# Neighbour sort of a two-layer graph kernel: masks and counts moved into the preparation, zero fills in eight pieces, ranks counted for four tiles at a time

## The chip, the cores and the metric

One NeuronCore of a Trainium2 chip runs the whole program. The metric is the time of one execution on the device in microseconds. Engines are named as in the profile: PE (TensorE), DVE (VectorE), ACT (ScalarE), POOL (GpSimd), and SP (SyncE), which only issues transfers.

## The reference

```python
edge_index = jnp.stack([src, dst])
x = _layernorm(x + _L0_gnn_ref(x, src, dst, edge_weight, L0_gnn_W1, L0_gnn_W2), axis=-1)
x = _layernorm(x + _L1_gnn_ref(x, edge_attr_64, L1_gnn_Wq, ..., edge_index), axis=-1)

def _L0_gnn_ref(embeddings, edge_row, edge_col, edge_val, W1, W2):
    gathered = embeddings[edge_col] * edge_val[:, None]
    relevant = jax.ops.segment_sum(gathered, edge_row, num_segments=N_NODES)
    non_interactive = relevant @ W1
    interactive = relevant * embeddings @ W2
    return non_interactive + interactive
```

There are 12500 nodes of 128 numbers and 412500 edges (each drawn edge in both directions and a loop a node), sorted by `dst`. The first layer is called with `edge_row = src` and `edge_col = dst`: rows of `x` are taken by the sorted index, weighted, and summed by the unsorted one. The second layer is attention over the same edges with edge features. All is float32.

## The kernel before

The program is a row of stages: `prepare`, `neighbours`, `nodes_one`, then attention and output. Only `prepare` and `neighbours` are edited.

Edges are cut into tiles of 128; `T` = 3232 tiles, eight tiles (`G`) are a group, so 404 groups (`NG`). Groups fall into four portions of `PG` = 101. The weighted rows must be summed by `src`, which is unsorted, so `neighbours` does a sort by buckets in DRAM. A bucket is 128 nodes; there are 98 (`BUCKETS`).

*Preparation* (`prepare`, L171 to L343) loads the edge lists, makes marks of first and last edges, turns them on PE, and stores tables. The block closes when its stores have landed.

*Counting.* `hi_col` is the bucket of each edge and `lo_col` its place in it (L564 to L569). Before a portion, DVE counts its edges in each bucket, one instruction a bucket over 808 tiles' columns (`count`, L577); for portion 0 all 98 stand ahead of everything, later ones go two a group. `plan` (L580) turns the counts into first rows.

*First half, a group* (`main`). SP loads `rel_bc` and eight windows of 128 rows of `x`, as the edges are sorted by `dst` (`load_edges`, L503). DVE makes a one-hot of `rel_bc` (`pick_of`), PE multiplies it with the window (`expand`, L762) and ACT drains it with the edge's weight into `msg` (`drain`, L836). Beside it each edge's row in DRAM is found: PE keeps for each bucket a running rank in `rank_ps`; `read` (L747) adds what lies in the tile ahead, DVE picks the edge's bucket from it (`position`, L628, two tiles at a time), then `settle` (L754) adds the rest, so PE and DVE take turns four times a group. `rows_of` (L638) turns ranks into row numbers, and POOL scatters the 128 messages of each tile with one indirect transfer (L911) into `msg_rows[p]`. `row` and `msg` have two slots; a slot is free when all eight scatters of two groups ago have landed (`scattered`).

*Second half, a pass* (`second`, `c`). A pass reads back nine tiles (`PASS`) of sorted messages (`load_back`, L517), DVE makes a one-hot of the place in the bucket (`place_of_rows`, L645, 128x1152), PE sums each three tiles into a window (`window`, L775), and DVE adds the window to `rel_acc` (`keep_window`, L656). Passes run `LAG` = PG + 1 groups behind: step g does the first half of group g and pass g - LAG. `back` and `place` have two slots. Rows that no message fills must be zero: eight indirect pads a portion (L898, POOL) and one fill of the last 102 tiles (`TAILS`; `fill_tail`, L851, issued by ACT at `plan_at(q)`, which is group 50, 151 and 252 for portions 1 to 3). `portion_whole` (L543) holds SP at the first pass of a portion until its scatters, pads and fill have landed.

Each engine's order is written by hand in its `body`; `march` cuts the steps at given groups, where hooks (plans, fills, pads, offsets) are called. On DVE the order of a step is `place_of_rows(c)`, `position(s, 0)`, masks and picks of the next group, `position(s, 1)`, `rows_of(s, 0)`, first sum, `position(s, 2)`, pick, second sum, counts, `position(s, 3)`, `rows_of(s, 1)`, third sum.

## Time and profile before

| | us |
|---|---|
| three runs | 10262.82, 10278.03 (median), 10294.21 |
| the profiled execution | 10279.39 |
| its span, first to last instruction | 10277.8 |
| `prepare` ends, `neighbours` begins | 137.7 |
| first scatter, last scatter | 317.3, 4949.1 |
| `neighbours` ends | 5563.3 |

Over the span PE is busy 7285.3 us (71%), DVE 6138.6 (60%), ACT 2848.9 (28%), POOL 6716.2 (65%). A busy time is a mean over stages that have different limits, so a stage is read by itself: which engine is busy there, and which wait ends last. Idle time of an engine that is not the limit costs nothing. Times of matmuls are modelled, and the spans of POOL are rough.

### The profile page before, as it was taken

The page shows a single profiled execution, that of the slowest core. Times are in us where ns is not written, and L with a number is a line of the kernel's source. Part 1 is how long each engine was busy: PE and PEld are TensorE (multiplying, and loading weights), DVE is VectorE, ACT ScalarE, POOL GpSimd, SP SyncE. Part 2 cuts the span into 40 slices and gives each one's busy share as a digit, 9 for nine tenths or more (in the row PEclk, how much of TensorE's full clock was granted, in tenths as well). Part 3 has the DMA queues.
Part 4 walks back from the last instruction along what each step waited for, and adds up shares of the span by engine and source line. Part 5 has one row for each costly group of instructions (what it writes and reads, how often), then busy time and mean ns, then how long its engine had stood idle before and what let it go on. Part 6 is the DMA issues. An engine that isn't in the chain of part 4 may idle for free. (4 is left out here: it accounts for less than half of the span.)

```text
span 10277.8 us, 225302 instructions
## 1 busy us (share of the span) xinstructions
PE 7285.3 (71%) x53790; PEld 5940.9 (58%) x53791; DVE 6138.6 (60%) x19338; ACT 2848.9 (28%) x7000; POOL 6716.2 (65%) x6616
## 2 busy tenths in 40 slices
PE   0354556566665666666666688888888888888887
PEld 0343446556564656666555466666666666666665
DVE  6353348655775556556445666666666666666665
ACT  1121222122221222222000244444344444444443
POOL 0576777677776777777100477777777777777771
PEclk5556668777787878778778899999999999999996
DMA  8555456666666666666433577777777777777772
GB/s 100 154 133 159 131 144 183 178 196 180 168 178 185 178 167 184 176 176 179 109 99 108 174 209 208 207 208 208 205 208 207 209 208 209 208 209 206 207 210 68
DMA packets 2425936, 1806.23 MB, mean 176 GB/s; under 512 B 814096, under 2 KB 2167762, under 8 KB 2418930
## 3 DMA queue, kind: packets, MB, share of 16 engines
q1 hardware_dynamic: 1709316, 965.47, 35.8%
q0 software_dynamic: 285632, 699.58, 23.2%
q10 hardware_dynamic: 430895, 140.08, 5.7%
q8 instruction: 40, 0.66, 0.0%
q14 instruction: 53, 0.43, 0.0%
HBM read 1494.68 MB, written 343.52 MB: 179 GB/s over the span
## 5 line engine op out<-in xcount | busy, mean ns | idle before, releaser
L911 POOL DMA_INDIRECT msg_rows<-nb_msg,nb_row x3232 | 3340.9, 1034 | 1317.2 <-issue 981.2
L1508 POOL DMA_INDIRECT kv<-kv_rows,edge_words x3232 | 3253.9, 1007 | 991.4 <-issue 961.4
L745 PE MATMUL rank_ps<-nb_onehot,nb_ones_b 128*128 128x98 bf16 x3232 | 721.2, 246 | 1531.5 <-DVE nb_pos_junk L634 896.5
L745 PEld LDWEIGHTS rank_ps<-nb_onehot,nb_ones_b 128*128 128x128 bf16 x3232 | 362.3, 116 | 1747.4 <-DVE nb_pos_junk L634 1030.4
L789 PE MATMUL win_ps<-nb_place,nb_back 128*128 128x128 f32 x7272 | 1305.4, 329 | 0.0
L789 PEld LDWEIGHTS win_ps<-nb_place,nb_back 128*128 128x128 f32 x7272 | 1292.9, 245 | 11.2
L770 PE MATMUL exp_ps<-nb_x_win,nb_pick 128*128 128x128 f32 x6464 | 1208.7, 349 | 107.6 <-DMA nb_x_win<-in_x 107.6
L770 PEld LDWEIGHTS exp_ps<-nb_x_win,nb_pick 128*128 128x128 f32 x6464 | 1126.2, 262 | 108.9 <-issue 108.8
L843 ACT ACTIVATE nb_msg<-exp_ps,w_col 128x128 f32<-128x128 f32 x3232 | 901.7, 377 | 1028.2 <-PE exp_ps L770 1018.9
L1543 PE MATMUL ring_ps<-pick,q_win 128*128 128x128 f32 x6464 | 972.2, 296 | 220.9 <-DVE pick L1671 193.9
L1906 ACT ACTIVATE acc<-out_ps 128x1022 f32 x808 | 823.9, 1020 | 1079.0 <-DVE acc L1789 668.0
L1543 PEld LDWEIGHTS ring_ps<-pick,q_win 128*128 128x128 f32 x6464 | 820.4, 199 | 461.6 <-DVE pick L1671 218.3
L1608 PE MATMUL out_ps<-put,kv 128*128 128x128 f32 x6464 | 951.9, 291 | 123.0 <-ACT acc L1906 113.6
L1678 DVE TENSOR_TENSOR prod<-ke_ps,q_edge 128x512 f32<-128x512 f32 x808 | 556.8, 689 | 770.0 <-PE ke_ps L1559 504.2
L634 DVE SCALAR_TENSOR_TENSOR nb_pos_junk<-rank_ps,nb_onehot 128x98 f32<-128x98 f32 x3232 | 705.2, 256 | 488.5 <-PE rank_ps L745 471.8
L1608 PEld LDWEIGHTS out_ps<-put,kv 128*128 128x128 f32 x6464 | 797.7, 194 | 267.3 <-ACT acc L1906 214.5
L661 DVE TENSOR_TENSOR rel_acc<-rel_acc,win_ps 128x384 f32 x1212 | 670.2, 553 | 436.7 <-PE win_ps L789 385.2
L838 ACT ACTIVATE nb_msg<-nb_lo_col 128x8 f32 (+1 forms) x404 | 87.5, 217 | 2767.2 <-DMA msg_rows<-nb_msg,nb_row 2673.9
L783 PE MATMUL win_ps<-nb_blank_b 128*128 128x384 bf16 x1212 | 485.0, 400 | 421.8 <-DVE nb_place L649 421.0
L643 DVE CAST nb_row<-nb_pos 128x4 int32<-128x4 f32 x808 | 158.5, 196 | 996.1 <-DMA msg_rows<-nb_msg,nb_row 967.9
L1876 ACT ACTIVATE q_edge<-ring_ps 128x512 f32<-128x512 f32 x808 | 484.2, 599 | 841.7 <-PE ring_ps L1543 824.1
L649 DVE TENSOR_TENSOR nb_place<-iota_n,nb_back 128x1152 f32<-128x1152 f32 x404 | 547.9, 1356 | 192.6 <-DMA nb_back<-msg_rows 183.0
(220 smaller groups left out, 10747.5 us busy)
## 6 DMA issues: line engine op xcount, KB each, us to landing
nb_back<-msg_rows SPq DMA_DIRECT2D x404, 580.5 KB
nb_x_win<-in_x SPq DMA_DIRECT2D x3232, 64.0 KB
q_win<-q_rows SPq DMA_DIRECT2D x3232, 64.0 KB
nb_rel_bc<-rel_x SPq DMA_DIRECT2D x404, 256.0 KB
rel<-rel_flat SPq DMA_DIRECT2D x202, 512.0 KB
attr<-in_edge_attr ACTq DMA_DIRECT2D x804, 128.0 KB
msg_rows<-nb_msg,nb_row POOLq DMA_INDIRECT x3232
kv<-kv_rows,edge_words POOLq DMA_INDIRECT x3232
```

Of the source, the lines that this page charges most:

```text
L634: nc.vector.scalar_tensor_tensor(out=pos_junk[:, i], in0=rank_ps[:, i, :], scalar=1.0, in1=onehot[:, b, j, :], op0=ALU.mult, op1=ALU.mult, ...
L661: nc.vector.tensor_tensor(here, here, win_ps[i], ALU.add).then_inc(kept, 1)
L745: return nc.tensor.matmul(to, lhs, hot_cols, start=False, stop=True, skip_group_check=True)
L770: mm = nc.tensor.matmul(exp_ps[k][:, i, :], pick[:, b, j * P:(j + 1) * P], x_win[:, b, j, :], start=True, stop=True)
L789: mm = nc.tensor.matmul(win_ps[i][:, columns[t]], back[:, b, j, 0:D], place[:, b, j, :], start=False, stop=True, skip_group_check=True)
L843: last = nc.scalar.activation(msg[:, b, j, 0:D], exp_ps[k][:, i, :], ACT.Copy, scale=w_col[:, bass.ds(s.g * G + j, 1)])
L911: pool.indirect_dma_start(out=msg_rows[p], out_offset=bass.IndirectOffsetOnAxis(ap=row[:, b, j:j + 1], axis=0), in_=msg[:, b, j, :], in_of ...
L1508: pool.indirect_dma_start(out=kv[:, 2 * i + u, j, :], out_offset=None, in_=kv_rows, in_offset=bass.IndirectOffsetOnAxis(ap=edge_words[:, i ...
L1543: mm = nc.tensor.matmul(to[:, s, :], q_win[:, u, k % 2 * S + s, :], pick[:, k % 2, s, :], start=True, stop=True)
L1608: nc.tensor.matmul(out_ps[:, 0, columns[s]], msg[:, s, :], put[:, k % 2, s, :], start=(s == 0), stop=True, skip_group_check=True)
L1678: nc.vector.tensor_tensor(prod[:, k % 2], ke_ps[k % 2][:], q_edge[:, k % 2], ALU.mult).then_inc(prod_ready[k], 1)
L1906: nc.scalar.activation(acc[:, :, bass.ds(first + 1, SP - 1)], out_ps[:, :, 1:SP], ACT.Copy).then_inc(out_kept[k], 1)
```

## The change

1. `bins`, `hi_col`, `lo_col` and the 98 counts of portion 0 are made by DVE at the end of `prepare`; the constants of `neighbours` are nine, not thirteen, and ACT's zeroing of `rel_acc` waits for none of them.
2. The fill of a portion's last tiles is issued in eight pieces, one a group, from group 4 for portion 0 and from `plan_at(q) + 8` for the others.
3. `LAG` is PG + 3.
4. `rank_ps` holds four tiles; `read`, `position` and `settle` work on four, twice a group. `pos_junk` is bf16 with four slots.
5. `scattered` is kept for each half of a slot, and rows and messages wait for their half. `load_back` is three transfers, each behind the window that frees its part.
6. `place_of_rows` is made for the next pass, after the first sum, and `first_place` makes the first one. PE's `expand(s, 0)` stands ahead of `settle(s, 0)`.

The core of the diff; left out are declarations, semaphore counts that follow from these, and the hooks' lists:

```diff
+                nc.vector.tensor_scalar(bins[:], iota_n[:, 0:BUCKETS], float(P), None, ALU.mult).then_inc(const_done, 1)
+                nc.vector.tensor_scalar(hi_wide, src_col[:, 0:T], -(P - 1) / 2.0, TO_128, ALU.add, ALU.add
+                                        ).then_inc(const_done, 1)
+                dve.wait_ge(const_done, 5)
+                nc.vector.tensor_scalar(hi_col[:], hi_wide, -TO_128, None, ALU.add).then_inc(const_done, 1)
+                dve.wait_ge(const_done, 6)
+                nc.vector.tensor_tensor(lo_col[:], src_col[:, 0:T], hi_col[:], ALU.subtract)
+                for k in range(BUCKETS):
+                    wait(dve, counted, k - 1)
+                    nc.vector.tensor_scalar(cnt_junk[:, k % 2], hi_col[:, 0:PT], bins[:, k:k + 1], None,
+                                            ALU.is_equal, ALU.add, accum_out=cnt[:, k:k + 1]).then_inc(counted, 1)
...
+    LAG = PG + 3
...
+        pos_junk = sb("pos_junk", [P, 4, BUCKETS], BF16)
...
+        rank_ps = rank_bank[:, 0:4 * BUCKETS].rearrange("p (i k) -> p i k", i=4)
...
+        def tail_at(q, i):
+            return 4 + i if q == 0 else plan_at(q) + 8 + i
...
-                    wait(sp, win_done, 3 * (c.g - 1))
-                    sp.dma_start(back[:, b], msg_rows[p][bass.ds((c.g - p * PG) * (PASS * P), PASS * P), :]
-                                 .rearrange("(t p) w -> p t w", p=P)).then_inc(back_in[b], 16)
+                    for i in range(3):
+                        if c.has_from(2):
+                            wait(sp, win_done, 3 * (c.g - 2) + i + 1)
+                        at = (c.g - p * PG) * (PASS * P) + i * (3 * P)
+                        sp.dma_start(back[:, b, 3 * i:3 * i + 3], msg_rows[p][bass.ds(at, 3 * P), :]
+                                     .rearrange("(t p) w -> p t w", p=P)).then_inc(back_in[b], 16)
...
                 def rows_of(s, h):
                     b = s.slot
                     dve.wait_ge(pos_done, s.g * G + 4 * (h + 1))
-                    if h == 0:
-                        wait(dve, scattered[b], (s.uses - 1) * 16 * G)
+                    wait(dve, scattered[b][h], (s.uses - 1) * 64)
...
                     if second:
-                        place_of_rows(c)
                         base = load_bases(c, p)
                     if main:
                         position(s, 0)
+                        rows_of(s, 0)
                     if more:
                         hot_of(ahead)
+                    if second:
+                        keep_window(c, 0, base[0])
+                        if not isinstance(s.u, int) or s.lo + s.k < ALL - 1:
+                            place_of_rows(c.plus(1))
+                    if more:
                         pick_of(ahead, 0)
                     if main:
                         position(s, 1)
-                        rows_of(s, 0)
+                        rows_of(s, 1)
                     if second:
-                        keep_window(c, 0, base[0])
-                    if main:
-                        position(s, 2)
+                        keep_window(c, 1, base[1])
                     if more:
                         pick_of(ahead, 1)
-                    if second:
-                        keep_window(c, 1, base[1])
                     if counting is not None:
                         for i in range(2):
                             at = s.g * 2 + (i - 2 * ((counting - 1) * PG + 1))
                             count(counting, bass.ds(at, 1), i, at + BUCKETS * counting)
-                    if main:
-                        position(s, 3)
-                        rows_of(s, 1)
                     if second:
                         keep_window(c, 2, base[2])
...
-                for k in range(BUCKETS):
-                    count(0, slice(k, k + 1), k % 2, k)
+                def first_place():
+                    dve.wait_ge(msg_ready, 2)
+                    place_of_rows(Turn(0, 0, 0))
...
                 def read(s, a):
-                    b = s.slot
+                    four = onehot[:, s.slot, 4 * a:4 * a + 4, :]
                     if a == 0:
                         pe.wait_ge(hot, s.g + 1)
-                    pair = onehot[:, b, 2 * a:2 * a + 2, :]
-                    rank(ones_b[:], rank_ps[:, 1, :], pair[:, 0, :])
-                    rank(below_b[:], rank_ps, pair).then_inc(read_done, 1)
+                    for i in range(3):
+                        rank(ones_b[:], rank_ps[:, i + 1:4, :], four[:, i:i + 1, :].to_broadcast([P, 3 - i, BUCKETS]))
+                    rank(below_b[:], rank_ps, four).then_inc(read_done, 1)
 
                 def settle(s, a):
-                    b = s.slot
-                    pair = onehot[:, b, 2 * a:2 * a + 2, :]
-                    pe.wait_ge(pos_done, s.g * G + 2 * (a + 1))
-                    rank(ones_b[:], rank_ps[:, 0, :], pair[:, 1, :])
-                    rank(from_b[:], rank_ps, pair)
+                    four = onehot[:, s.slot, 4 * a:4 * a + 4, :]
+                    pe.wait_ge(pos_done, s.g * G + 4 * (a + 1))
+                    for i in range(1, 4):
+                        rank(ones_b[:], rank_ps[:, 0:i, :], four[:, i:i + 1, :].to_broadcast([P, i, BUCKETS]))
+                    rank(from_b[:], rank_ps, four)
...
                         window(c, 0)
                     if main:
+                        expand(s, 0)
                         settle(s, 0)
                         read(s, 1)
-                        expand(s, 0)
-                        settle(s, 1)
-                        read(s, 2)
                     if second:
                         window(c, 1)
                     if main:
                         expand(s, 1)
-                        settle(s, 2)
-                        read(s, 3)
+                        settle(s, 1)
                     if second:
                         window(c, 2)
-                    if main:
-                        settle(s, 3)
...
-                    if k == 0:
-                        wait(act, scattered[b], (s.uses - 1) * 16 * G)
-                        nc.scalar.activation(msg[:, b, :, D:D + 1],
-                                             lo_col[:, bass.ds(s.g * G, G)].rearrange("p (j a) -> p j a", a=1), ACT.Copy)
+                    wait(act, scattered[b][k], (s.uses - 1) * 64)
+                    nc.scalar.activation(msg[:, b, 4 * k:4 * k + 4, D:D + 1],
+                                         lo_col[:, bass.ds(s.g * G + 4 * k, 4)].rearrange("p (j a) -> p j a", a=1), ACT.Copy)
...
-                def fill_tail(q):
+                def fill_tail(q, i):
                     def act_on():
-                        wait(act, tail_filled, 16 * q)
-                        act.wait_ge(plan_dve, PLAN_DVE * q + 3)
+                        if i == 0:
+                            wait(act, tail_filled, 128 * q)
+                            act.wait_ge(plan_dve, PLAN_DVE * q + 3)
                         at = act.value_load(tail_row[0:1, q:q + 1], min_val=P, max_val=(PT + BUCKETS) * P)
                         act.dma_start(msg_rows[q][bass.ds(at, TAILS * P), :]
-                                      .rearrange("(t a r) w -> t a (r w)", a=8, r=ROWS16),
-                                      zeros[0:TAILS, :].rearrange("t (a x) -> t a x", a=1)
-                                      .to_broadcast([TAILS, 8, ROWS16 * MW])).then_inc(tail_filled, 16)
+                                      .rearrange("(t a r) w -> t a (r w)", a=8, r=ROWS16)[:, i, :],
+                                      zeros[0:TAILS, :]).then_inc(tail_filled, 16)
```

## Rows read from the trace of the kernel before

**Rows 1.** Busy time by stretch; columns as in the first line.
```profile
core 0: us, PE busy (x) PEld busy (x) DVE busy (x) ACT busy (x) POOL busy (x), PEclk, DMA share, GB/s
...
3850.00:4940.00 1090.00, 735.20 (x5209) 666.01 (x5210) 647.69 (x2450) 236.85 (x882) 823.28 (x785) 0.80 0.64 178
4950.00:5560.00 610.00, 389.75 (x2110) 358.48 (x2111) 297.28 (x402) 0.00 (x0) 0.05 (x1) 0.76 0.38 99
600.00:880.00 280.00, 144.99 (x812) 117.62 (x812) 144.87 (x635) 58.88 (x225) 210.69 (x214) 0.60 0.53 139
...
5563.00:10277.00 4714.00, 4018.94 (x32260) 3026.03 (x32260) 2989.93 (x8362) 1841.61 (x3260) 3330.06 (x3338) 0.95 0.71 197
```

**Rows 2.** POOL's timeline: start, us, instruction, idle before and its releaser.
```profile
715.63 0.96 POOL L911 DMA_INDIRECT msg_rows<-nb_msg,nb_row  x1 [0.30 <-DVE nb_row L643]
716.90 1.46 POOL L911 DMA_INDIRECT msg_rows<-nb_msg,nb_row  x1 [0.30 <-issue]
```

**Rows 3.** DVE's timeline from the preparation to the counts.
```profile
137.66 1.84 DVE L556 TENSOR_SCALAR nb_bins<-iota_n 128x98 f32<-128x98 f32 x1 [54.60 <-PEq L215]
...
144.70 3.53 DVE L569 TENSOR_TENSOR nb_lo_col<-src_col,nb_hi_col 128x3232 f32<-128x3232 f32 x1
...
148.88 1.05 DVE L577 TENSOR_SCALAR_CACHE_REDUCE nb_cnt_junk<-nb_hi_col,nb_bins 128x808 bf16<-128x808 bf16 x1
...
207.39 1.05 DVE L577 TENSOR_SCALAR_CACHE_REDUCE nb_cnt_junk<-nb_hi_col,nb_bins 128x808 bf16<-128x808 bf16 x1
```

**Rows 4.** SP's and ACT's timelines at the start of the stage.
```profile
151.31 10.33 SPq L534 DMA_DIRECT2D mark_rows<-marks  x16
...
148.26 12.57 ACT L874 ACTIVATE rel_acc<-iota_n 128x512 f32<-128x512 f32 x24 [104.65 <-DVE nb_lo_col L569]
```

**Rows 5.** POOL's timeline, first pad and first scatter.
```profile
247.87 1.03 POOL L898 DMA_INDIRECT msg_rows<-nb_zeros,nb_pad_row  x1 [107.28 <-DVE nb_pad_row L598]
...
317.27 0.99 POOL L911 DMA_INDIRECT msg_rows<-nb_msg,nb_row  x1 [57.25 <-DMA msg_rows<-nb_zeros,nb_pad_row]
```

**Rows 6.** Transfers issued before 350 us: KB each, us to landing.
```profile
msg_rows<-nb_zeros ACTq DMA_DIRECT2D x1, 6579.0 KB
```

**Rows 7.** Short stretches with columns as in rows 1.
```profile
263.00:268.00 5.00, 0.00 (x0) 0.00 (x0) 0.00 (x0) 0.00 (x0) 0.00 (x0) 0.67 0.99 279
318.00:323.00 5.00, 0.00 (x0) 0.00 (x0) 0.00 (x0) 0.00 (x0) 3.78 (x5) 0.50 1.01 340
2020.00:2040.00 20.00, 0.97 (x5) 0.98 (x6) 1.36 (x1) 0.00 (x0) 0.00 (x0) 0.50 0.41 152
```

**Rows 8.** POOL's timeline, the longest idle time after a fill.
```profile
3263.39 0.97 POOL L911 DMA_INDIRECT msg_rows<-nb_msg,nb_row  x1 [45.80 <-ACT nb_msg L843]
```

**Rows 9.** POOL's timeline at the first pass of portion 1.
```profile
2623.80 0.96 POOL L911 DMA_INDIRECT msg_rows<-nb_msg,nb_row  x1 [6.67 <-DVE nb_row L643]
```

**Rows 10.** Groups of instructions by shape: count, busy us, mean ns.
```profile
L745 PE MATMUL rank_ps<-nb_onehot,nb_ones_b 128*128 128x98 bf16 x3232 | 721.2, 246 | 1531.5 <-DVE nb_pos_junk L634 896.5 <-issue 627.3 <-DVE nb_onehot L614 2.6
L745 PE MATMUL rank_ps<-nb_onehot,nb_below_b 128*128 128x196 bf16 x1616 | 502.3, 311 | 0.0
```

**Rows 11.** SP's timeline in a group with both halves.
```profile
2513.03 3.95 SPq L510 DMA_DIRECT2D nb_x_win<-in_x  x8
2517.27 0.39 SPq L520 DMA_DIRECT2D nb_back<-msg_rows  x1
```

**Rows 12.** SP issues the first read-back of portion 3, DVE gets it.
```profile
4951.77 28.27 SPq L520 DMA_DIRECT2D nb_back<-msg_rows  x6
4956.08 1.36 DVE L649 TENSOR_TENSOR nb_place<-iota_n,nb_back 128x1152 f32<-128x1152 f32 x1 [14.04 <-DMA nb_back<-msg_rows]
```

**Rows 13.** Waits from 5000 to 5500 us: in total, times, longest.
```profile
PE win_ps L783 <- DVE nb_place L649: 178.9, 84, 2.2
```

**Rows 14.** Timeline of one of the last passes.
```profile
5254.35 0.33 PE L783 MATMUL win_ps<-nb_blank_b 128*128 128x384 bf16 x1 [2.10 <-DVE nb_place L649]
...
5255.40 0.53 PE L783 MATMUL win_ps<-nb_blank_b 128*128 128x384 bf16 x1
```

More of the change, by code:

```diff
@@ L163, in build_gnn @@
             w_col = sb("w_col", [P, TP])
+            hi_col = sb("hi_col", [P, T], BF16)
+            lo_col = sb("lo_col", [P, T])
+            bins = sb("bins", [P, BUCKETS])
+            cnt = sb("cnt", [P, BUCKETS])
+            cnt_junk = sb("cnt_junk", [P, 2, PT], BF16)
+            counted = mid.enter_context(nc.semaphore("counted"))
             prepare(nc, locals())
@@ L390, in neighbours @@
     rel_acc, passed = e["rel_acc"], e["passed"]
-    LAG = PG + 1
+    hi_col, lo_col, bins, cnt, cnt_junk = e["hi_col"], e["lo_col"], e["bins"], e["cnt"], e["cnt_junk"]
+    LAG = PG + 3
     PTP = PG * PASS
@@ L488, in scattered_by @@
         def scattered_by(p, parity):
-            return sum(1 for g in range((p + 1) * PG) if g % 2 == parity) * 16 * G
+            return sum(1 for g in range((p + 1) * PG) if g % 2 == parity) * 16 * 4
         with nc.Block() as block:
@@ L629, in position @@
                     b = s.slot
-                    dve.wait_ge(read_done, s.g * 4 + a + 1)
-                    wait(dve, pos_done, s.g * G + 2 * a)
-                    for i in range(2):
-                        j = 2 * a + i
+                    dve.wait_ge(read_done, s.g * 2 + a + 1)
+                    wait(dve, pos_done, s.g * G + 4 * a)
+                    for i in range(4):
+                        j = 4 * a + i
                         nc.vector.scalar_tensor_tensor(
@@ L923, in _ @@
                 for b in range(2):
-                    pool.wait_ge(scattered[b], scattered_by(PORTIONS - 1, b))
+                    for h in range(2):
+                        pool.wait_ge(scattered[b][h], scattered_by(PORTIONS - 1, b))
 def tables_hook(eng, tables, p):
```

66 lines of the change are left out of this document (29 added, 37 removed).

## The prediction

> **What bounds the kernel now.** I read the stretches first (busy time, clock and DMA share by stage), because the change touches one stage and the start of it. The stage of neighbours runs from 137.7 to 5563.3 us; what follows is not edited, and I leave its 4714 us as they are. Inside the stage the bound changes three times [rows 1]. From 600 to 880 us, where only the first half of the work runs, POOL is busy 75% and every other engine under 53%. From 3850 to 4940 us, with both halves, POOL is at 76%, PE at 67% at clock 0.80, DMA share 0.64. From 4950 to 5560 us POOL is empty and PE is busy 64%, DVE 49%. Then I read POOL's own timeline: its scatters stand 1.26 us apart, 0.96 busy and 0.30 that the trace calls issue, and a 1.4 us one comes now and then [rows 2]. Eight of these are 10.1 us a group. Real groups take 280/214x8 = 10.5 us in the first stretch and 1090/785x8 = 11.1 us in the second [rows 1], nearly all of it POOL's own pace. So in the first 4950 us only what starts or stops POOL counts. POOL's few long idle times, and the chain of the last 600 us, are what is left to win.
>
> **1. Counts and masks into the preparation.** DVE ends its work there at 137.66 - 54.60 = 83.1 us and starts again at 137.66, because the block waits for its stores [rows 3]. It then makes constants and runs 98 counts from 148.88 to 244.4 us (0.975 us apart; one starts at 207.39). Moved are bins 0.15, the three passes for hi and lo (1.8, 1.84, 3.5: 7.1 together) and the counts 95.5: 102.8 us. They now begin at 83.1 and end at 185.9; with some 2 us for the block to close the next one starts at 188. Left in front of the plan are 11.2 - 7.3 = 3.9 us, so the plan starts at 192 and not 244.4: 52 us gained. Of the 102.8 us, 54.6 hide behind the stores; the rest now sets the end of the preparation. What SP and ACT did during the counts loses its cover: two groups of windows, 16 copies of marks (10.3 us of issue) and ACT's zeroing of the sums (12.6 us and one more of 0.6) [rows 4]. ACT is done at 201.5, before it has a message to write.
>
> **2. The zero fill of portion 0.** The first scatter waits until eight pads have landed: 247.87 to 317.27 us [rows 5]. With them runs one fill of 6579 KB [rows 6]. Stretches show that pads and fill together move 279 GB/s at a DMA share of 0.99; later the fill goes on at a share near 0.4 and 140 to 184 GB/s [rows 7]: few of the 16 engines have work, and the rest of the pads waits in line on those. Now the fill starts only at group 4. Pads are 8x98x8256 bytes (from the code) = 6.5 MB, 23 us at 279; and up to half as long again with the copies of marks and the tables beside them, 35 us. I take the landing at 195.7 + 35 = 231 us. Gain to the first scatter: 86 us, the 52 included. POOL then idles 17 us more in two waits before it runs evenly, while the fill is still under way; I count half of it as gained, 9 us. Together **95** (52 if the pads land no sooner after the plan; 119 if they land in 25 us and both gaps go).
>
> **3. Fills of portions 1 to 3.** Each puts POOL to rest: 36.1 + 4.3 us, 33.0 + 16.5, 12.7 + 45.8, in sum 148.4 us (the longest stands in [rows 8]). There the DMA share is 0.41 at 152 GB/s with PE and POOL idle, while at 318 to 323 us two table copies with a descriptor a row moved 340 GB/s at 1.01 [rows 7]. Eight pieces are 822 KB each, 5.5 us at 152 GB/s or 2.5 at 340; I take the first, the row of this very copy. A group with both halves needs 178x11.1 = 1.98 MB, 7.1 us at the 279 of a full stretch [rows 7]; 5.5 + 7.1 = 12.6 against 11.1 costs 1.5 us a group, 12 a portion. In the first half alone (139x10.5 = 1.46 MB) it is 10.7 against 10.5, 2 a portion. That makes 26; a loop in which a late load delays the next (step 5) makes it 45. Gain **103** (20 to 148). The row shows that during the fill the DMA share falls to 0.41 with work waiting [rows 7]. The Trainium skill, "DMA: Bandwidth & Descriptors", section "Why a DMA increments its semaphore by 16 and not by 1", says that a copy uses the largest number of engines up to 16 that divides its outermost size; 102 tiles give 6, in the whole fill and in each piece, so splitting doesn't speed it. The trace agrees with a share near 6/16; by that rule 152 and not 340 GB/s holds for a piece, as the row has it.
>
> **4. LAG from PG+1 to PG+3.** When the read-back of a new portion starts, it waits for the last scatter of the portion two groups ago. POOL stops there for 6.7 us at 2623.80 [rows 9] and 2.8 at the next group, one pair of three, about 10.3 us each. With two more groups the scatters have landed. Gain **28** of 31. The two more passes at the end run while POOL finishes group 403 (DVE's last row copy is at 4934.3, POOL's last scatter at 4949.1), and cost nothing.
>
> **5. Ranks for four tiles, and the new order.** Per group PE does the same 16 rank matmuls, but 2x2x(294+196+98+392) = 3920 columns in place of 2352. From 98 to 196 columns a matmul grows by 65 ns [rows 10], so 1568 columns more are 16x0.065 = 1.0 us. PE is idle 3.6 us a group [rows 1] and this hides. DVE and PE hand over twice a group, not four times. What matters is where `place_of_rows` goes: it is made for the next pass, and ahead of `position(s, 1)`. It waits for a load that SP issues behind eight windows (3.95 us), marks (0.65) and now three pieces of 0.39 [rows 11]. Landing takes 4.3 us on idle queues for the whole [rows 12], of which 1.75 are bytes at 330 GB/s, so 2.8 to 4.3 for the last third. Then place 1.36, pick 0.48, position 0.75: 12 us from one group's expand to the next group's settle. PE's part is 0.67x11.1 + 1.0 = 8.5 us a group and some 0.7 of handing over; of these 7.2 lie ahead of it and 2 behind (a settle and a window), so two groups take 21.2 us, 10.6 each. POOL's 11.1 still leads, by little; I charge 0.1 us for 302 groups, **-30** (0 to -150). A finer wait for the row and message buffers (half a group) helps POOL's supply, but it is not what stops it.
>
> **6. The last 101 passes.** Here PE idles 178.9 us in 84 passes, 2.13 each, until `place` is made [rows 13]; in the pass shown PE starts when DVE has made it after the third sum [rows 14]. From 4956.08 [rows 12] to the end of the stage at 5563.3 it is 6.01 us a pass. With `place` made after the first sum of the pass before, PE waits for it no more. Next is the load: it starts when PE has left the slot; 0.1 + 2.8 + 1.36 + 0.15 = 4.4 us until PE may use it, shared by two slots: (W + 4.4)/2 with W PE's own time. W is 389.75/101 = 3.9 us at clock 0.76 [rows 1], so 4.15; I take 4.2, gain **183**. At the full level alone (2.4 GHz) W would be 3.9x0.76 = 2.9 us and the pass 3.7, gain 233; at the half level alone (1.2 GHz) W would be up to 5.9, but as a blank matmul takes only 1.6 times as long there (0.53 for 0.33) [rows 14], I put it at 2.9x1.6 = 4.7, gain 132. Rows show the first window after the idle time at the full level (0.33 for the blank matmul), the next at half (0.53) [rows 14], and the following stages with PE busy 85% at 0.95 [rows 1]. The Trainium skill, "TensorE: Matmul & The Clock Gate", section "HAM oscillation — how this bites in real kernels", says that waits between short bursts send the clock back; by it a filled PE would stay at the full level and the gain be 233. The trace agrees as far as 0.95 against 0.76 go.
>
> **Sum.** 95 + 103 + 28 - 30 + 183 = 379. The profiled execution took 10279.39 us (span 10277.8), 1.4 over the median of three; 10279.4 - 379 = **9900 us**.
>
> **Rivals.**
> - *The fill moves, it doesn't go.* Pieces on few engines hold up the windows in each group as much in sum as the whole did: step 3 gives 20, and 9900 + 83 = 9983. For it: share 0.41 in the fill. Against: pieces have a group's time between them.
> - *The loop through SP becomes the bound.* Period 11.7 us in 302 groups with both halves: 0.6x302 = 181 in place of 30, 10051. For: 10.6 against 11.1 and DMA at share 0.64. Against: POOL has up to two groups in store.
> - *Slower.* The same loop with PE at the half level: its 8.5 us a group at clock 0.80 become up to 8.5x0.80/0.50 = 13.6, and a load lands after 4.3 and over. It gives 13 us, 1.95x302 = 589, so 10279 - 409 + 589 = 10459. The place is DVE's wait for `back` ahead of `position(s, 1)`. The change loses as soon as the period passes 11.05 + 409/302 = 12.4 us. Against it: a PE that is busy without a break is at 0.95 elsewhere.
> - *All hidden.* Fills cost nothing, the last passes run at the full level: 9900 - 45 - 50 - 30 = 9775.
>
> **How the numbers follow.** My forecast 0.50 (own range 9820 to 9970), fill moves 0.15, loop bound 0.15, all hidden 0.10, slower 0.07, loop just at 12.4 so that nothing changes 0.03. The range 9760 to 10080 holds all but the last two. 0.3% (31 us) is about what a measurement of this kernel can tell from no change. Faster 0.90, same 0.03, slower 0.07.
>
> **What would show it.** Right: the last count near 186 us, first scatter near 231; no idle time of POOL over 10 us near a plan; scatters still 1.26 us apart and 11.1 us a group; in the last stretch passes of 4.2 us with the load as the last thing to come. Wrong: DVE's `place` waiting for `back` in most groups of the long stretch and POOL waiting for rows; the preparation ending late for another reason; a last pass still near 6 us.

## The result and the profile after

The changed kernel takes 10119.99 us (median of 4 runs, 10107.7 to 10130.02) against 10275.7 before (4 runs): ratio 0.9847, 95% interval 0.9827 to 0.9866. It is faster by 1.5%, clear of noise, but 220 us above the forecast of 9900, 150 above my own range (to 9970) and 40 above the wider one (to 10080). Its profiled execution has a span of 10106.1 us, 171.7 less than before.

Busy time by stretch of the kernel after (columns as in [rows 1]); the lines answer to those of [rows 1], the last to the stretch of the last passes:

```profile
core 0: us, PE busy (x) PEld busy (x) DVE busy (x) ACT busy (x) POOL busy (x), PEclk, DMA share, GB/s
600.00:880.00 280.00, 154.87 (x840) 126.09 (x840) 129.94 (x625) 66.66 (x256) 214.73 (x215) 0.69 0.56 154
...
3850.00:4900.00 1050.00, 672.93 (x4690) 584.24 (x4688) 582.83 (x2214) 217.80 (x880) 744.81 (x710) 0.82 0.62 167
5000.00:5400.00 400.00, 261.50 (x2044) 240.62 (x2043) 278.54 (x403) 2.60 (x3) 0.00 (x0) 0.98 0.58 146
```

The first stretch is as it was. In the second POOL made 785 scatters in 1090 us before and makes 710 in 1050 now: 11.1 us a group became 1050/710x8 = 11.8. In the last stretch DVE has 403 instructions in 400 us, four a pass, so a pass takes 3.97 us instead of 6.01, and the granted clock is 0.98 instead of 0.76.

POOL's timeline of the kernel after, which answers to [rows 5], start, us, instruction, idle before:

```profile
195.75 1.03 POOL L912 DMA_INDIRECT msg_rows<-nb_zeros,nb_pad_row  x1 [4.24 <-DVE nb_pad_row L621]
...
228.39 0.99 POOL L925 DMA_INDIRECT msg_rows<-nb_msg,nb_row  x1 [20.52 <-DMA msg_rows<-nb_zeros,nb_pad_row]
```

```profile
274.22 0.96 POOL L925 DMA_INDIRECT msg_rows<-nb_msg,nb_row  x1 [12.26 <-issue]
301.57 0.95 POOL L925 DMA_INDIRECT msg_rows<-nb_msg,nb_row  x1 [7.04 <-issue]
329.04 0.95 POOL L925 DMA_INDIRECT msg_rows<-nb_msg,nb_row  x1 [7.53 <-issue]
```

The first scatter starts 89 us sooner. Then POOL stands still again and again. The waits that end at 301.57 and 329.04 (and two more, at 355.29 and 382.13) fall in the groups in which the eight pieces of portion 0's fill are issued. The one that ends at 274.22 is not of that kind, as ACT issues the first piece only at 275.87. It waits for windows, which reach PE at 270.16. SP's eight loads from 255.80 take 11.16 us to issue, while the DMA engines are full (share 1.02) and PE, DVE and ACT stand still. ACT has issued its two table copies at 248.07 and 248.76; that they are what fills the engines is argued, as no run leaves them out.

```profile
255.80 11.16 SPq L536 DMA_DIRECT2D nb_x_win<-in_x  x8
```

```profile
262.00:267.00 5.00, 0.00 (x0) 0.00 (x0) 0.00 (x0) 0.00 (x0) 0.00 (x0) 0.50 1.02 249
```

The kernel before has such a wait too, of 12.54 us at 364.19.

From the starts of the scatters in POOL's timeline (eight a group; group g begins with scatter 8g) the whole difference can be laid out. Us of each stretch of groups:

| groups | before | after | gained | forecast |
|---|---|---|---|---|
| to the first scatter | 317 | 228 | 89 | 86 |
| 0 to 30 | 331 | 352 | -21 | 9 |
| 50 to 66 (fill, first half only) | 215 | 176 | 39 | 38 |
| 151 to 168 and 252 to 269 (fills, both halves) | 489 | 488 | 1 | 65 |
| 100-110, 201-210, 303-312 (starts of read-back) | 325 | 315 | 11 | 28 |
| the rest with both halves, to the last scatter | 2704 | 2849 | -146 | -30 |
| last scatter to the end of the span | 5329 | 5135 | 194 | 183 |

The 5 us that are missing to 171.7 lie in groups 30 to 50 and 66 to 100. The forecast for the two later fills is what is left of its 103. The waits of the kernel after from 3850 to 4900 us say which engine is late now (us in total, times, longest):

```profile
ACT nb_msg L859 <- PE exp_ps L792: 732.6, 161, 13.1
...
PE rank_ps L767 <- DVE nb_pos_junk L657: 306.4, 72, 8.6
DVE nb_place L671 <- DMA nb_back<-msg_rows: 240.9, 44, 7.8
POOL msg_rows L925 <- issue: 228.5, 626, 2.3
...
POOL msg_rows L925 <- ACT nb_msg L859: 41.5, 34, 3.9
POOL msg_rows L925 <- DVE nb_row L665: 34.8, 50, 3.8
...
ACT nb_msg L854 <- DMA msg_rows<-nb_msg,nb_row: 0.2, 1, 0.2
```

and the same view and stretch of the kernel before, where DVE and ACT were ahead and waited for POOL's scatters to free their buffers:

```profile
ACT nb_msg L838 <- DMA msg_rows<-nb_msg,nb_row: 758.7, 95, 11.7
DVE nb_row L643 <- DMA msg_rows<-nb_msg,nb_row: 242.4, 85, 7.0
POOL msg_rows L911 <- issue: 240.8, 699, 5.5
```

So the bound has moved. Before, ACT lost 758.7 us to full buffers; now it loses 0.2 us to them and 732.6 to PE. PE waits for positions (306.4), which on DVE stand behind `place`, and `place` waits for the read-back (240.9, in 44 of 88 groups). One turn of that loop, SP's timeline of the kernel after:

```profile
4310.29 4.12 SPq L536 DMA_DIRECT2D nb_x_win<-in_x  x8
4314.69 0.63 SPq L539 DMA_DIRECT2D head_marks<-mark_rows  x1
4315.63 1.67 SPq L549 DMA_DIRECT2D nb_back<-msg_rows  x3
```

its DVE timeline:

```profile
4298.68 1.36 DVE L671 TENSOR_TENSOR nb_place<-iota_n,nb_back 128x1152 f32<-128x1152 f32 x1 [6.48 <-DMA nb_back<-msg_rows]
...
4320.59 1.36 DVE L671 TENSOR_TENSOR nb_place<-iota_n,nb_back 128x1152 f32<-128x1152 f32 x1 [4.07 <-DMA nb_back<-msg_rows]
4321.87 0.48 DVE L648 TENSOR_SCALAR nb_pick<-nb_rel_bc,part 128x512 f32<-128x512 bf16 x1
4322.27 0.25 DVE L657 SCALAR_TENSOR_TENSOR nb_pos_junk<-rank_ps,nb_onehot 128x98 bf16<-128x98 f32 x1
```

and its PE timeline:

```profile
4301.21 0.67 PE L767 MATMUL rank_ps<-nb_onehot,nb_ones_b 128*128 128x98 bf16 x3 [7.26 <-DVE nb_pos_junk L657]
4301.67 0.53 PE L767 MATMUL rank_ps<-nb_onehot,nb_from_b 128*128 128x392 bf16 x1
4302.00 0.53 PE L805 MATMUL win_ps<-nb_blank_b 128*128 128x384 bf16 x1
...
4323.12 0.67 PE L767 MATMUL rank_ps<-nb_onehot,nb_ones_b 128*128 128x98 bf16 x3 [4.86 <-DVE nb_pos_junk L657]
```

PE settles at 4301.21 and, two groups on, at 4323.12. Between them stand SP's eight window loads, the marks, the three read-backs, 3.3 us from the last issue to `place`, then pick and positions. The wait comes in every second group, as two slots take turns.

### The profile page after: what moved, and what is told of

It reads as the page before. It is cut to its first block and busy times, and to the rows that moved or that the text cites. A ratio compares the mean times of both kernels' runs of the same rounds, so it can differ in the third digit from the quotient of the medians.

```text
span 10106.1 us, 226994 instructions
## 1 busy us (share of the span) xinstructions
PE 7229.1 (72%) x53790; PEld 5790.9 (57%) x53791; DVE 6078.1 (60%) x19338; ACT 2887.8 (29%) x7404; POOL 6721.2 (67%) x6616
## 5 line engine op out<-in xcount | busy, mean ns | idle before, releaser
L767 PE MATMUL rank_ps<-nb_onehot,nb_ones_b 128*128 128x294 bf16 (+2 forms) x4848 | 849.4, 295 | 1694.6 <-DVE nb_pos_junk L657 1412.2
L767 PEld LDWEIGHTS rank_ps<-nb_onehot,nb_ones_b 128*128 128x128 bf16 x4848 | 437.6, 113 | 1983.9 <-DVE nb_pos_junk L657 1503.2
L811 PEld LDWEIGHTS win_ps<-nb_place,nb_back 128*128 128x128 f32 x7272 | 1168.7, 224 | 98.6 <-issue 54.9
L811 PE MATMUL win_ps<-nb_place,nb_back 128*128 128x128 f32 x7272 | 1185.9, 308 | 0.0
L792 PE MATMUL exp_ps<-nb_x_win,nb_pick 128*128 128x128 f32 x6464 | 1041.6, 315 | 131.5 <-DMA nb_x_win<-in_x 131.5
L792 PEld LDWEIGHTS exp_ps<-nb_x_win,nb_pick 128*128 128x128 f32 x6464 | 992.6, 231 | 135.8 <-issue 110.5
L657 DVE SCALAR_TENSOR_TENSOR nb_pos_junk<-rank_ps,nb_onehot 128x98 bf16<-128x98 f32 x3232 | 641.3, 254 | 369.0 <-PE rank_ps L767 322.4
L1785 DVE TENSOR_TENSOR put<-iota_n,put_words 128x512 f32<-128x512 f32 x808 | 564.0, 698 | 132.3 <-issue 132.3
L1570 PE MATMUL ke_ps<-ident,kv 128*128 128x128 f32 x3232 | 450.0, 285 | 234.3 <-DMA kv<-kv_rows,edge_words 234.1
L1758 DVE TENSOR_TENSOR kv<-kv,weight 128x512 f32<-128x512 f32 x808 | 555.7, 688 | 59.2 <-ACT weight L1903 58.5
```

Source lines behind the costliest of these rows:

```text
L657: nc.vector.scalar_tensor_tensor(out=pos_junk[:, i], in0=rank_ps[:, i, :], scalar=1.0, in1=onehot[:, b, j, :], op0=ALU.mult, op1=ALU.mult, ...
L767: return nc.tensor.matmul(to, lhs, hot_cols, start=False, stop=True, skip_group_check=True)
L792: mm = nc.tensor.matmul(exp_ps[k][:, i, :], pick[:, b, j * P:(j + 1) * P], x_win[:, b, j, :], start=True, stop=True)
L811: mm = nc.tensor.matmul(win_ps[i][:, columns[t]], back[:, b, j, 0:D], place[:, b, j, :], start=False, stop=True, skip_group_check=True)
L1785: nc.vector.tensor_tensor(put[:, k % 2], iota_n[:].rearrange("p (a e) -> p a e", a=1).to_broadcast([P, S, P]), put_words[:, c.slot, 0, k * ...
```

## The experiments

All edits are made to the kernel after, but for the tenth. Ratios are to runs of the kernel before on the same chip. The kernels did not all run on one chip, so a difference of two medians carries some 20 us of the chip; the ratios take that out, and where it matters both are given. "With both halves" means groups 312 to 403, from POOL's timeline.

**1. `place` later.** Is it the place of `place_of_rows`, ahead of `position(s, 1)`, that closes the loop?

```diff
                     if second:
                         keep_window(c, 0, base[0])
-                        if not isinstance(s.u, int) or s.lo + s.k < ALL - 1:
-                            place_of_rows(c.plus(1))
...
                         rows_of(s, 1)
                     if second:
+                        if not isinstance(s.u, int) or s.lo + s.k < ALL - 1:
+                            place_of_rows(c.plus(1))
                         keep_window(c, 1, base[1])
```

> The changed kernel (10120 us) with place_of_rows for the next pass moved behind position(s, 1) and rows_of(s, 1), ahead of the second sum; nothing else. Loop theory: in steps with both halves DVE waits for the read-back ahead of position(s, 1), and that makes 11.8 us a group of 11.1. Then this kernel has 11.1 again, 302 x 0.7 = some 200 us less, 9920 us, and the last 101 passes stay at about 4.1 us. Rival, wider rank matmuls and four tiles at a hand-over are what costs: still 11.8 us a group, 10120 us.

Measured: 9819.39 us, 0.9569 (0.9553 to 0.9585). A group with both halves takes 10.78 us instead of 11.85. The loop is shown, and the rival (wider rank matmuls, four tiles at a hand-over) is out, as both are still there. The time is 100 us below what I expected, since I took the 11.15 us of before for POOL's floor: with the loop open a group is faster than that.

**2. Fills of 96 descriptors.**

```diff
-    .rearrange("(t a r) w -> t a (r w)", a=8, r=ROWS16)[:, i, :],
-    zeros[0:TAILS, :]).then_inc(tail_filled, 16)
+    .rearrange("(m r) w -> m (r w)", r=ROWS16)[96 * i:96 * i + 96, :],
+    zeros[0:96, :]).then_inc(tail_filled, 16)
+# and after the eighth a ninth of 48; the waits for tail_filled count 144 a portion
```

> The changed kernel with the zero fill cut otherwise: the same 816 chunks of 8256 bytes, in eight pieces of 96 chunks and a ninth of 48 instead of eight of 102. Few-engines theory: a piece of 102 holds up the window loads because few of the 16 DMA engines carry it; SP needs 9.3 us for eight loads beside a piece, 4 us elsewhere. With 96 chunks SP stays at 4 us, the waits of 5 to 12 us in the eight groups go, 50 us in portions 2 and 3 each and 25 at the start: some 110 us less, 10010 us. Rival, the bytes are what costs however they are spread: no change, 10120 us.

Measured: 10006.66 us, 0.9753 (0.9737 to 0.9769), 113 us less by the medians, 96 by the ratios. Ten microseconds beside a piece, in the stretches of the kernel after:

```profile
2034.00:2044.00 10.00, 1.43 (x11) 1.14 (x11) 3.57 (x14) 1.18 (x5) 7.33 (x7) 0.73 0.53 161
```

and of this kernel:

```profile
2008.00:2018.00 10.00, 5.90 (x33) 5.26 (x34) 5.10 (x24) 0.64 (x4) 6.47 (x7) 0.70 0.83 222
```

The DMA share beside a piece rises from 0.53 to 0.83. SP's timeline shows what that does to the queue, in the kernel after:

```profile
2034.93 9.12 SPq L536 DMA_DIRECT2D nb_x_win<-in_x  x8
```

and here:

```profile
2022.03 6.21 SPq L536 DMA_DIRECT2D nb_x_win<-in_x  x8
```

That is less than 9.12, but not the 4 I had expected. Groups 151 to 168 fall from 14.16 to 12.80 us, groups 4 to 30 from 11.39 to 10.43: POOL's idle times of 7 us at 301 and 329 us are gone. The Trainium skill, "DMA: Bandwidth & Descriptors", section "Why a DMA increments its semaphore by 16 and not by 1", says that a copy uses the largest number of engines up to 16 that divides its outermost size: 6 for 102, 16 for 96. This pair of kernels agrees with it, 0.53 against 0.83.

**3. Read-back ahead of the edge loads.** The same loop, opened in SP and not in DVE.

```diff
                 def body(s, lo):
+                    if has_pass(lo):
+                        load_back(s.plus(-LAG), (lo - LAG) // PG)
                     if lo < NG:
                         load_edges(s)
                         ...
-                    if has_pass(lo):
-                        load_back(s.plus(-LAG), (lo - LAG) // PG)
```

> The changed kernel with SP's order in a step turned round: the three read-backs ahead of the window loads. Loop theory: the read-back lands some 4.5 us sooner after PE has freed its slot, the loop is shorter by half of that, and POOL leads again at 11.1 us a group: some 150 to 200 us less, about 9950 us; at best equal to moving place. Rival, DMA throughput under load is the limit: no change, 10120 us. If window loads become late instead, DVE and PE wait for them and the time is 10150 or more.

Measured: 9781.21 us, 0.9536 (0.952 to 0.9552), 339 us less by the medians, 319 by the ratios, and again far more than expected. A group takes 10.66 us. Its waits from 3850 to 4600 us:

```profile
ACT nb_msg L854 <- DMA msg_rows<-nb_msg,nb_row: 548.0, 141, 5.8
DVE nb_row L665 <- DMA msg_rows<-nb_msg,nb_row: 156.5, 97, 3.1
POOL msg_rows L925 <- issue: 154.5, 507, 0.3
...
ACT nb_msg L859 <- PE exp_ps L792: 16.7, 24, 1.5
```

POOL is the bound again: no idle time of it is over 0.3 us. The group of instructions says the same of `place`, in the kernel after:

```profile
L671 DVE TENSOR_TENSOR nb_place<-iota_n,nb_back 128x1152 f32<-128x1152 f32 x404 | 547.5, 1355 | 823.9 <-DMA nb_back<-msg_rows 823.3
```

and here:

```profile
L671 DVE TENSOR_TENSOR nb_place<-iota_n,nb_back 128x1152 f32<-128x1152 f32 x404 | 546.0, 1351 | 61.6 <-DMA nb_back<-msg_rows 61.6
```

**4. One whole fill again**, issued at `plan_at(q)` + 8 (at group 4 for portion 0).

```diff
-    .rearrange("(t a r) w -> t a (r w)", a=8, r=ROWS16)[:, i, :],
-    zeros[0:TAILS, :]).then_inc(tail_filled, 16)
+    .rearrange("(t a r) w -> t a (r w)", a=8, r=ROWS16),
+    zeros[0:TAILS, :].rearrange("t (a x) -> t a x", a=1)
+    .to_broadcast([TAILS, 8, ROWS16 * MW])).then_inc(tail_filled, 16)
# for i in range(1), waits of 16 a portion
```

> The changed kernel with the zero fill of a portion in one piece again, issued where the first piece stood. If splitting gave nothing in the portions with both halves, as the trace of after suggests (group 151 to 168 took as long as before), only portion 1 pays, about +39 us, and the start gives back what its pieces cost, up to -25: 10120 to 10160 us. If the split is what saved the stalls of portions 2 and 3 and something else took the gain, +100 us more: 10240 us.

Measured: 10148.59 us, 0.9901 (0.9884 to 0.9917). By the spans (10148.8 and 10106.1) splitting gave 43 us: 16 to the end of group 29 and 33, 20 and 7 in the three fills, less some 33 that the groups between and the last passes lost; why these lost is not shown. As pieces of 102 the split does little.

**5. Experiments 2 and 3 together.**

> The changed kernel with the two edits that paid put together: read-backs ahead of the window loads on SP, and the fill in pieces of 96 chunks with a last one of 48. Loop theory and few-engines theory name different costs, so they add: 9781 less 113 and thus 9670 us; beside a piece a group takes 11 to 11.5 us and not 12.5. Rival, both edits only give the same slack to the window loads: no better than the read-back edit alone, 9780 us.

Measured: 9734.19 us, 0.9479 (0.9463 to 0.9495), the fastest kernel here, between what the two theories gave. The gains don't quite add: by the ratios 96 and 319 us alone, 378 together. The four kernels tell apart what a fill costs. For the two fills with both halves, each 17 groups, us over the pace of the groups around them (11.85, 11.84, 10.66 and 10.76):

| | loop closed | loop open |
|---|---|---|
| pieces of 102 | 39 + 46 = 85 (after) | 33 + 31 = 64 (experiment 3) |
| pieces of 96 | 16 + 18 = 34 (experiment 2) | 10 + 12 = 22 (experiment 5) |

So the few engines of a piece cost 42 to 51 us of the 85, and the closed loop 12 to 21.

**6. Experiment 3 with `LAG = PG + 1`.**

> The changed kernel with read-backs ahead of the window loads (9781 us), and LAG at PG + 1 again. If the first read-back of a portion has to wait for the last scatter, DVE and PE stand behind it: POOL idles 10 us or a little more at each of three portions, as before the change, since place is even made a step earlier: 9815 to 9840 us. If the longer lag pays nothing, 9781 us; two passes less at the end could then even save 8 us.

Measured: 9791.44 us, 0.9533 (0.9517 to 0.9549): no difference to experiment 3 that can be told, less than expected. Stretch by stretch there is one, and it cancels. The three starts of read-back take 11.32, 11.61 and 11.67 us a group instead of 10.75, 10.64 and 10.71, 23 us in sum; from the last scatter to the end it is 5120 instead of 5137.

**7. The 98 counts back in the stage of neighbours**, the constants left where they are.

```diff
+                for k in range(BUCKETS):
+                    count(0, slice(k, k + 1), k % 2, k)
                 plan(0)
```

> The changed kernel with the 98 counts of portion 0 back in the stage of neighbours, ahead of the plan; bins, hi and lo stay in the preparation. The preparation then ends near 138 us again, bounded by its stores, and the plan starts at 138 + 3.9 + 95.5 = 237 us, not 192: 45 us more, 10165 us, if the pads land 33 us after they start as in the changed kernel; a little less, 30 us more, if copies of marks now out of the way let them land sooner. Rival, the gain at the start came from the fill alone: 10120 us.

Measured: 10132.36 us, 0.9865 (0.9848 to 0.9881), 12 us more by the medians and 22 by the spans. The first scatter is late by 45 us (273.73), as expected, but 33 come back: groups 0 to 4 take 10.38 us instead of 13.99 and groups 4 to 30 10.69 instead of 11.39.

**8. `place` at the start of its own pass**, as before the change, everything else kept.

```diff
                     if second:
+                        place_of_rows(c)
                         base = load_bases(c, p)
...
                         keep_window(c, 0, base[0])
-                        if not isinstance(s.u, int) or s.lo + s.k < ALL - 1:
-                            place_of_rows(c.plus(1))
```

> The changed kernel with place_of_rows for the pass of this step at the start of the step, as before the change. Loop theory: the read-back then has a whole step to land, the groups with both halves go back to 10.8 to 11.1 us; but the last 101 passes lose what the early place gave and take 6.0 us again, 194 us more. Together 10120 - 280 + 190 = 10030 us. If instead the last passes stay at 4.1 us, the gain there came from the finer loads and not from the order: 9840 us.

Measured: 10091.03 us, 0.9819 (0.9803 to 0.9836), 29 us less, not the 90 expected. Two large effects nearly cancel: groups with both halves fall to 11.03 us, and from the last scatter to the end it is 5352 us instead of 5135. The early `place` costs a little more in the long stretch than it gives in the last passes; with the loop open (experiments 1 and 3) both are to be had.

**9. Experiments 1, 2 and 3 together.**

> SP's three loads of back ahead of the edge loads, fills in pieces of 96 descriptors, and place_of_rows(c + 1) after rows_of(s, 1). Theory (the two order edits open the same loop, from SP's late back load over place and position to settle; once it is open, POOL's own scatters set 10.7 to 10.8 us for a group): the same time as with the first two edits alone, 9734 us, within 20 us. Rival (place still stands ahead of position in groups whose load was late, and each edit opens part of the loop): 20 to 60 us less, 9675 to 9715 us. A third: place made late delays the passes behind the last scatter, as it did when it was alone (5149 against 5135 us behind the last scatter): up to 15 us more.

Measured: 9769.68 us, 0.9523 (0.9503 to 0.9543), 35 more than experiment 5 by the medians and 45 by the ratios. None of the three theories gave that. The loop is open, so a late `place` gives nothing, but PE now waits for it: this kernel's first windows, by group of instructions,

```profile
L805 PE MATMUL win_ps<-nb_blank_b 128*128 128x384 bf16 x1212 | 425.8, 351 | 296.2 <-DVE nb_place L671 217.3 <-DVE rel_acc L683 77.9
```

and those of experiment 5:

```profile
L805 PE MATMUL win_ps<-nb_blank_b 128*128 128x384 bf16 x1212 | 448.8, 370 | 151.0 <-DVE rel_acc L683 76.5 <-DVE nb_place L671 74.5
```

That wait alone is no cause, as POOL is still the bound; its scatters are longer (below).

**10. The kernel before with SP's two loads exchanged.** The edit of experiment 3, in the kernel before.

> The kernel before with one edit: SP issues the back load ahead of the edge loads. Theory (before, place stood at the start of the step and had waited for the load in few groups but those behind the last scatter, so SP's order was in no loop; it is the new place of place_of_rows, between the two positions, that put it in one): within 40 us of before, 10240 to 10290 us. Rival (the same loop through SP's edge loads already held before's groups at 11.15 us; opened, they go at 10.7): 0.4 us by 304 groups, 120 us less, 10150 us.

Measured: 10251.52 us, 0.9992 (0.9981 to 1.0003): nothing that can be told, 12 us by the medians. `place` waits 26.4 us for anything instead of 192.6, and that is off the path. So the edit that is worth 319 to 339 us after the change was worth at most some 20 before it: the change itself closed the loop.

**11. Experiment 5 with one read-back per pass** instead of three, which waits for the whole pass two before.

```diff
-                    for i in range(3):
-                        if c.has_from(2):
-                            wait(sp, win_done, 3 * (c.g - 2) + i + 1)
...
+                    wait(sp, win_done, 3 * (c.g - 1))
+                    sp.dma_start(back[:, b], ...).then_inc(back_in[b], 16)
```

> Back loads ahead of the edge loads and fills of 96 descriptors as before, but the back load is again one DMA that waits for all three windows of the pass two before. Theory (with the loop open the load has time in the groups; in the passes behind the last scatter it is issued only after the third window, so up to one window's time later in a loop of two passes): groups unchanged at 10.8 us, the passes behind the last scatter 4.2 to 4.8 us each instead of 4.2, in all 9735 to 9800 us. Rival (three DMAs cost SP and the queue more than their early release gives): 10 to 40 us less than 9734.

Measured: 9831.31 us, 0.957 (0.9547 to 0.9593), 97 us more than experiment 5. From the last scatter to the end it is 9833.4 - 4631.3 = 5202 us instead of 5145, 0.6 us a pass. The rest, 50 us by the spans, lies in the groups, 10.93 us instead of 10.76; these I hadn't expected.

**12. Experiment 5 with ranks for two tiles at a time**, settle and read in the order of before.

```diff
-                    wait(dve, pos_done, s.g * G + 4 * a)
-                    for i in range(4):
-                        j = 4 * a + i
+                    wait(dve, pos_done, s.g * G + 2 * a)
+                    for i in range(2):
+                        j = 2 * a + i
```

> The kernel with back loads ahead of the edge loads and fills of 96 descriptors, but ranks counted for two tiles at a time again (four positions with a wait each in a group, settle and read in the order of the kernel before; place_of_rows stays behind the first kept window). It tells what the four-tile ranks themselves give. Theory (four turns between PE and DVE in a group are the loop that held before's groups at 11.15 us; two turns let POOL set 10.7 to 10.8): groups with both halves go back to 11.1 us or more, 303 groups by 0.35 to 0.45 us, so 105 to 140 us more than 9734 us: 9840 to 9875 us. Rival (POOL's scatters set the pace with two or four turns, and only a late back load slowed it): groups stay at 10.8 us, 9720 to 9750 us.

Measured: 9897.62 us, 0.964 (0.9625 to 0.9654), 163 more than experiment 5. Four tiles at a time, with the order that goes with them, are worth that much once the loop is open; the edit changes both. Its size is a little over what my theory gave (105 to 140), its cause is another. Waits of this kernel from 3850 to 4600 us:

```profile
ACT nb_msg L861 <- DMA msg_rows<-nb_msg,nb_row: 567.3, 133, 5.1
...
POOL msg_rows L936 <- issue: 158.4, 520, 0.3
```

Four turns between PE and DVE hold nobody up: POOL idles 0.3 us a scatter, as in experiment 3. Its own time has grown. Its busy time from 3850 to 4500 us in experiment 3:

```profile
3850.00:4500.00 650.00, 501.34 (x489) 0.83 0.68 185
```

and in this one:

```profile
3850.00:4500.00 650.00, 508.67 (x465) 0.81 0.65 176
```

501.34/489 = 1.025 us a scatter against 1.094. With the 0.30 between them, eight are 10.6 and 11.15 us, and the kernels' groups take 10.66 and 11.20.

## Why the prediction was wrong, step by step

*Steps 1 and 2 (start).* Counts, plan and pads came as worked out: last count at 187.2 us, first pad at 195.75, first scatter at 228.39 for 231. What failed is "I count half of it as gained": instead of 9 us gained, groups 0 to 30 lost 21. Copies of marks and the fill's pieces, which ran beside the counts and pads before, now run beside scatters (experiments 2 and 7). This is cover that I named and priced at nothing. The 95 us were 68: 27 us missed.

*Step 3 (fills).* Portion 1 gained 39 us. In the portions with both halves the step "12.6 against 11.1 costs 1.5 us a group" failed: a fill costs 39 and 46 us, not 12, and the two portions gained 1 us of 65. Here the rival "the fill moves, it doesn't go" is what happened. The sum left out that a piece on few engines slows SP's issue of window loads from 4 to 9 us. That alone is most of it, as a fill in pieces of 102 still costs 33 and 31 us with the loop open (experiment 3); the closed loop adds the rest. The 12 us come true only with pieces of 96 and the loop open (10 and 12, experiment 5), and the sum had not been made for those. 63 us missed.

*Step 4 (LAG).* The saving was 23 us where experiment 6 isolates it, and "cost nothing" of the two passes more was wrong: there they cost 17 us. In the kernel after, the three starts gained 11 of 28: 17 us missed.

*Step 5 (order), the one that decided.* I drew the right loop, with its right place, and computed "21.2 us, 10.6 each". The 43 turns from 3850 to 4900 us take 23.7 on the mean, 11.85 each: PE's part 9.4 (I had 9.2) and from the expand to the settle 14.3 (I had 12). So the stretch from expand to settle is the term that was too small. In the turn that is shown it was 13.9: SP begins its windows 1.1 us after the expand (which ends at 4309.2), the gaps between its issues are 0.6 in sum, and three read-backs take 1.67 and not 1.17. That turn is one of the short ones, 21.9 with 8.0 for PE. Short turns (22.0 on the mean) and long ones (25.2) mostly alternate, and in the long ones PE's part is 10.5. PE has idled 7.26 us before the settle at 4301.21, and the clock granted from 4301.2 to 4304 is 0.50, the lower of the two levels (1.2 GHz): 0.53 us for the blank matmul at 4302.00, 0.33 at full. "POOL's 11.1 still leads, by little" was the error in judgement: the two periods differed by 5%, and the loop's came out 12% longer than worked out. The rival "the loop through SP becomes the bound" (11.7 us, chance 0.15) is what happened; the time that I gave it, 10051, is 70 too low, as it took the other steps for granted. And 11.1 was not POOL's own floor: in experiment 3 it goes to 10.66. The term measured -146 instead of -30, 116 us missed, and experiment 3 shows that the change with the loop open would have been 319 to 339 us faster still.

*Step 6 (last passes).* Forecast 183, measured 194, but that it came so near is luck. The forecast was a pass of 4.2 us, with 3.9 of PE's own time and the load as the next limit; a pass takes 3.97, with 2.6 of PE's time, and "next is the load" was wrong. PE and DVE take turns, and nobody waits for the load. What the passes gained more, the two passes of step 4 took back in part. Waits of the kernel after from 5000 to 5400 us, which answer to [rows 13]:

```profile
DVE rel_acc L683 <- PE win_ps L811: 85.1, 95, 1.1
...
PE win_ps L805 <- DVE rel_acc L683: 76.0, 46, 1.7
...
PE win_ps L805 <- DVE nb_place L671: 46.3, 50, 1.4
```

The clock of 0.98 in place of 0.76 is what the prediction took from the Trainium skill as a rival value: "TensorE: Matmul & The Clock Gate", section "HAM oscillation — how this bites in real kernels", waits between bursts send the clock back. The row agrees with the level. The gain of 233 us that I gave for it did not come: PE takes 261.5/101 = 2.6 us a pass, but with the turns a pass is 3.97 and not 3.7.

*The sum.* 27 + 63 + 17 + 116 us missed, 11 and 5 us better elsewhere: 207 us, from 379 to 172.

## What to carry to other kernels

When a wait is moved ahead of work on the critical path, write down the whole loop it closes, through every queue, with the gaps between issues as well as the issues, and compare periods. Here the loop was 5% shorter than POOL's pace on paper and 12% longer in the trace than on paper, so a lead as small as that is none. Issue the transfer that such a wait needs first in its queue, ahead of loads that have time. Split a copy into pieces only with a count of descriptors that lets all DMA engines work, and look at what runs beside each piece.

## What the runs showed that I had not expected

Where POOL is the bound, a scatter's own length sets the pace, and it depends on what DVE is doing when the scatter begins. POOL's timeline in experiment 12:

```profile
4103.41 1.90 POOL L936 DMA_INDIRECT msg_rows<-nb_msg,nb_row  x1 [0.31 <-issue]
4105.61 0.96 POOL L936 DMA_INDIRECT msg_rows<-nb_msg,nb_row  x1 [0.30 <-issue]
```

and DVE's:

```profile
4103.12 1.35 DVE L671 TENSOR_TENSOR nb_place<-iota_n,nb_back 128x1152 f32<-128x1152 f32 x1
4104.39 0.48 DVE L648 TENSOR_SCALAR nb_pick<-nb_rel_bc,part 128x512 f32<-128x512 bf16 x1
```

The first scatter begins under `place` and ends at 4105.31, 0.84 us after `place` has ended. In experiment 3 POOL and DVE show

```profile
4105.65 1.29 POOL L925 DMA_INDIRECT msg_rows<-nb_msg,nb_row  x1 [0.30 <-issue]
```

```profile
4104.76 1.35 DVE L671 TENSOR_TENSOR nb_place<-iota_n,nb_back 128x1152 f32<-128x1152 f32 x1
```

0.83 us again. In both a `pick` stands right behind `place`, but it is not what holds the scatter: in experiment 8 none follows, and a scatter from 3997.30 to 3999.10 ends 0.84 us after a `place` that ended at 3998.26. This holds without exception. From 3850 to 4500 us in the fourteen kernels with a trace, 1100 scatters took over 1.1 us. Each began while DVE was in a `place`, in the one-hot of the next group or, in some 50 cases, in a `pick`, and each ended 0.80 to 0.86 us after that instruction. Where the scatter began first and the instruction after it, as in 1468 cases, it took no longer than 1.1 us.

So the pace follows from how often a scatter begins under one of these, and how early in it. In the same stretch 48 of 465 scatters are over 1.7 us in experiment 12, 29 of 470 before, 16 of 438 after and 2 of 489 in experiment 3. The mean explains the pace of every version whose loop is open, as (mean + 0.30)x8: 10.6 us for 1.026 (experiment 3), 10.7 for 1.037 (1), 10.7 for 1.040 (5), 10.8 for 1.051 (9), 10.9 for 1.061 (11), 11.0 for 1.074 (8), 11.2 for 1.097 (12). The Trainium skill, "SBUF — State Buffer", section "SBUF: two separate sides", says that VectorE and GpSimd share a pair of ports as an exclusive lock: whichever starts first has it for its whole instruction, VectorE only in a two-port mode or, against a GpSimd operation that reads SBUF, with two inputs in SBUF. It also says that while VectorE runs in a two-port mode, GpSimd can't write the descriptors of a DMA that it issues. The rows agree in that the one that began first is not held up by the other, and in that a scatter waits for DVE's end and does not slow in proportion. That the versions differ by the phase in which `place` and the one-hot meet the scatters is read from the traces; no run moved one of them by itself against POOL.
